# Both attentions with the values stationary, small reciprocals spread afterwards, and a negated k with a scaled minimum

## The chip, the cores and the metric

One of the cores of a Trainium2 chip runs the whole program. The metric is the device time of one execution in microseconds (us): 3941.79 us is the median of three runs of the kernel before (3940.18 to 3948.78).

## The reference

Eight sequences of 512 tokens of width 512, fp32. A cross-attention block, then two layers, each a local attention and a gated MLP.

```python
x = x + cross(layernorm(x), ctx, mask)         # 16 heads of 32, 77 keys
h = layernorm(x)                               # x + ffn(h), ffn of two layers:
for l in range(2):
    q, k, v = split(shift_token(h) @ wqkv[l])  # 8 heads of 64
    q, k = l2norm(q) * qs[l], l2norm(k) * ks[l]
    q, k = rotary_xpos(q, k)                   # tables of cos, sin and decay
    sim = 8 * q @ k.T                          # masked: keys i-256 .. i, within two windows
    h = h + softmax(sim) @ v @ wo[l]
    h = h + gated_mlp(layernorm(shift_token(h)))
out = x + h
```

## The kernel before

The program is five blocks, one after the other, with a barrier between: cross attention, local attention, MLP, local attention, MLP. Each keeps its weights on the chip and loops over the eight sequences, two per turn of the hardware loop (`over_sequences`). Projections are done as three matmuls on a high and a low part of each operand (`matmul3`, lines 19 to 21, fp32r); scores, transposes and weighted values are plain fp32 and each such matmul that isn't a transpose shows as two records in the trace.

Inside an attention block the order of work is written out by hand. A sequence is a row of steps t. In the local block (from line 592) there are 32 items, one for each of 4 query tiles q of 128 tokens and 8 heads h; a query tile sees 1, 2, 3 and 3 blocks of 128 keys. At step t TensorE does the scores of items t and t+1 (even t only, `scores`, line 863), the weighted values of item t-5 (`weighted_values`, line 883), the transposes of item t-3 (`transposed_probs`, line 869), and then the groups that the list `ORDER` names for this step: `q2`, `k3`, `v1'` and so on are projections (12 matmuls of 512 columns), `o0` to `o3` the output projections, `Th`, `Tq`, `Tk`, `To` groups of four transposes. A label with a prime belongs to the next sequence. Groups use two PSUM banks (`gen`) in turn, so a group waits until the one two before it has been read. VectorE does for each item the masked score with its row maximum (`tops`, line 1010) and the negated, scaled maximum (line 1013); ScalarE the exponential (line 937), which takes the norm of q as its scale; ScalarE and VectorE copy the transposed probabilities in turn (lines 943 and 1019). GpSimd turns q and k by the rotary tables and scales k (lines 778 to 794). After a query tile VectorE inverts the row sums (128x8, line 1024) and multiplies the output bank by them (line 1027), TensorE transposes the product (`To`, line 843), ScalarE takes its high part (line 929), VectorE the low part (line 984).

In these weighted values the transposed probabilities (128 columns) are the weights that are loaded, and the values (64 columns) stream. The cross block (from line 83) already has it the other way: v is loaded, 32 columns for each of four heads that write to four groups of 32 output partitions, and the probabilities stream (line 378). Its output comes out transposed, so the reciprocals must be transposed too: VectorE writes them 32 times over (128x512, `inverted`, line 528), TensorE transposes them (`Ti`, line 343), and `scaled` multiplies (line 536). `SPLIT_STEP` has ScalarE take the high part of the product ahead of that step's groups.

## Time and profile before

| | us |
|---|---|
| median of three runs | 3941.79 |
| profiled execution | 3941.23 |
| its span, first to last instruction | 3939.4 |
| TensorE busy (share of the span) | 3608.6 (92%) |
| VectorE busy | 1864.7 (47%) |
| ScalarE busy | 1301.5 (33%) |
| GpSimd busy | 863.9 (22%) |

In the span, the cross block lies at 0 to 599 us, the local attentions at 599 to 1457 and 2274 to 3130, and the MLPs behind each. In the rows below PE is TensorE's matmuls, PEld its weight loads, DVE VectorE, ACT ScalarE, POOL GpSimd; L883 is line 883 of the kernel.

### The profile page before, as it was taken

How to read it: one execution, taken by the hardware profiler on the slowest of the kernel's cores; microseconds unless marked ns; L12 is line 12 of the kernel's file. 1: busy time of each engine (PE TensorE's matmuls, PEld its weight loads, DVE VectorE, ACT ScalarE, POOL GpSimd, SP SyncE). 2: the span in 40 equal slices, each digit the busy share in tenths (PEclk: the TensorE clock that was granted, in tenths of full speed). 3: DMA queues.
4: the chain of work that ended last, by engine and by line, in shares of the span. 5: the costliest groups of instructions: out<-in, count | busy, mean ns of one | idle time of the engine just before them, and what ended most of it. 6: DMA issues, size and time to landing. Idle time of an engine off the chain costs nothing. (4 is left out here: it accounts for less than half of the span.)

```text
span 3939.4 us, 53652 instructions
## 1 busy us (share of the span) xinstructions
PE 3608.6 (92%) x18464; PEld 2788.8 (71%) x18464; DVE 1864.7 (47%) x4082; ACT 1301.5 (33%) x3076; POOL 863.9 (22%) x753
## 2 busy tenths in 40 slices
PE   7888886999999978999999969999999689999998
PEld 5666665777777756777777757777777577777776
DVE  5676674555555544333233255555555443333332
ACT  3444453444444431111111134444444311111111
POOL 1111104333233325000000043332333250000000
PEclk9999997999999988999999989999999899999999
DMA  2101102000000013000000020000000131111111
GB/s 77 66 34 43 59 33 85 20 23 22 23 22 22 12 44 88 27 28 27 27 27 27 11 84 20 23 22 23 22 22 12 46 86 27 27 27 27 27 31 18
DMA packets 105973, 137.06 MB, mean 35 GB/s; under 512 B 21994, under 2 KB 50650, under 8 KB 105708
## 3 DMA queue, kind: packets, MB, share of 16 engines
q1 hardware_dynamic: 101100, 125.29, 9.7%
q0 software_dynamic: 4608, 8.39, 1.4%
q8 instruction: 147, 2.41, 0.3%
q14 instruction: 118, 0.97, 0.1%
HBM read 83.33 MB, written 50.33 MB: 34 GB/s over the span
## 5 line engine op out<-in xcount | busy, mean ns | idle before, releaser
L19 PE MATMUL up_mlp<-hT_hi_mlp,w_hi_mlp 128*128 128x512 f32 (+1 forms) x1408 | 563.4, 400 | 17.9 <-DVE hT_lo_mlp L1363 11.0
L20 PE MATMUL up_mlp<-hT_lo_mlp,w_hi_mlp 128*128 128x512 f32 (+1 forms) x1408 | 560.9, 398 | 0.0
L21 PE MATMUL up_mlp<-hT_hi_mlp,w_lo_mlp 128*128 128x512 f32 (+1 forms) x1408 | 560.4, 398 | 0.0
L1371 DVE SCALAR_TENSOR_TENSOR u_mlp<-up_mlp,b_col_mlp,gelu_mlp 128x512 f32<-128x512 f32 (+1 forms) x176 | 132.1, 751 | 886.7 <-ACT gelu_mlp L1314 886.7
L1314 ACT ACTIVATE gelu_mlp<-up_mlp,b_col_mlp 128x512 f32<-128x512 f32 (+1 forms) x176 | 120.9, 687 | 1023.7 <-PE up_mlp L21 1023.6
L937 ACT ACTIVATE prob_att<-score_att,minus_top_att,rnorm_att 128x384 f32<-128x384 f32 (+2 forms) x512 | 320.4, 626 | 419.3 <-DVE minus_top_att L1013 408.4
L883 PEld LDWEIGHTS o_bank_att<-v_att,probT_att 128*128 128x128 f32 x2304 | 326.3, 205 | 114.6 <-issue 105.7
L1010 DVE CUSTOM_DVE_ANT_0 score_att<-s_bank_att,mask_att 128x384 f32<-128x384 f32 (+2 forms) x512 | 231.4, 452 | 264.4 <-PE s_bank_att L863 204.2
L883 PE MATMUL o_bank_att<-v_att,probT_att 128*128 128x64 f32 x2304 | 356.0, 287 | 0.1
L19 PE MATMUL gen_att<-w_hi_att,hT_hi_att 128*128 128x512 f32 x768 | 323.1, 421 | 35.8 <-ACT raw_att L922 19.0
L778 POOL TENSOR_TENSOR rot_cos_att<-raw_att,tab_att 128x512 f32<-128x512 f32 x128 | 164.2, 1283 | 850.0 <-ACT raw_att L922 850.0
L19 PEld LDWEIGHTS up_mlp<-hT_hi_mlp,w_hi_mlp 128*128 128x128 f32 (+1 forms) x1408 | 262.4, 186 | 94.7 <-DVE hT_lo_mlp L1363 14.5
L21 PEld LDWEIGHTS up_mlp<-hT_hi_mlp,w_lo_mlp 128*128 128x128 f32 (+1 forms) x1408 | 262.4, 186 | 69.8
L863 PE MATMUL s_bank_att<-kT_att,qT_att 64*128 64x384 f32 (+2 forms) x1024 | 266.7, 498 | 48.1 <-DVE top_att L1010 35.5
L20 PEld LDWEIGHTS up_mlp<-hT_lo_mlp,w_hi_mlp 128*128 128x128 f32 (+1 forms) x1408 | 262.6, 187 | 67.4
L20 PE MATMUL gen_att<-w_lo_att,hT_hi_att 128*128 128x512 f32 x768 | 308.2, 401 | 0.0
L21 PE MATMUL gen_att<-w_hi_att,hT_lo_att 128*128 128x512 f32 x768 | 307.8, 401 | 0.0
L19 PE MATMUL acc_mlp<-w_hi_mlp,u_hi_mlp 128*128 128x512 f32 (+1 forms) x704 | 281.8, 400 | 4.4 <-DVE u_lo_mlp L1375 4.4
L20 PE MATMUL acc_mlp<-w_lo_mlp,u_hi_mlp 128*128 128x512 f32 (+1 forms) x704 | 279.3, 397 | 0.0
L21 PE MATMUL acc_mlp<-w_hi_mlp,u_lo_mlp 128*128 128x512 f32 (+1 forms) x704 | 277.6, 394 | 0.0
L869 PE MATMUL t_bank_att<-ident,prob_att 128*128 128x128 f32 x1152 | 230.1, 293 | 0.0
L863 PEld LDWEIGHTS s_bank_att<-kT_att,qT_att 64*128 64x128 f32 x1024 | 109.3, 202 | 138.4 <-DVE top_att L1010 69.7
(152 smaller groups left out, 6268.5 us busy)
## 6 DMA issues: line engine op xcount, KB each, us to landing
z_att<-z SPq DMA_DIRECT2D x16, 1024.0 KB, 5.6
y<-z_att SPq DMA_DIRECT2D x64, 256.0 KB, 2.0
y_mlp<-y SPq DMA_DIRECT2D x16, 1024.0 KB
w_raw_mlp<-in_L_ffn_w_dram SPq DMA_DIRECT2D x60, 256.0 KB, 3.5
x_cross<-in_x_dram SPq DMA_DIRECT2D x8, 1024.0 KB, 5.8
out_dram<-x_cross SPq DMA_DIRECT2D x32, 256.0 KB, 2.1
z<-z_cross SPq DMA_DIRECT2D x32, 256.0 KB, 2.1
z<-y_mlp SPq DMA_DIRECT2D x32, 256.0 KB, 2.2
```

Source lines behind the costliest of these rows:

```text
L19: pe.matmul(out, lhs_hi, rhs_hi, start=first, stop=False)
L20: pe.matmul(out, lhs_hi, rhs_lo, start=False, stop=False)
L21: return pe.matmul(out, lhs_lo, rhs_hi, start=False, stop=last)
L778: pool.tensor_tensor(rot_cos[:, m, :].rearrange("p (h d) -> p h d", d=DH), raw[:, m, :].rearrange("p (h d) -> p h d", d=DH), tab[:, 2 * m, ...
L863: pe.matmul(s_bank[i % 2][:, 0:N], qT[rows, h // 2, q * P:(q + 1) * P], kT[rows, h // 2, (q + 1) * P - N:(q + 1) * P], start=True, stop=Tr ...
L869: mm = pe.transpose(t_bank[i % 2][:, b * P:(b + 1) * P], prob[:, i % 4, b * P:(b + 1) * P], ident[:, :])
L883: mm = pe.matmul(o_bank[q % 2][:, h * DH:(h + 1) * DH], probT[:, i % 2, b * P:(b + 1) * P], v[:, q + 1 - blocks + b, h * DH:(h + 1) * DH], ...
L937: act.activation(prob[:, i % 4, 0:N], score[:, i % 2, 0:N], ACT.Exp, bias=minus_top[:, i % 4:i % 4 + 1], scale=rnorm[:, q, h:h + 1], accum ...
L1010: dve.tensor_tensor_reduce(score[:, i % 2, 0:N], s_bank[i % 2][:, 0:N], mask[:, KEYS - N:KEYS], 1.0, -3e38, ALU.add, ALU.max, top[:, i % 4 ...
L1314: act.activation(gelu[0:r, :], bank[pair_of(p, place(c, after == 0)) + 1][0:r, :], ACT.Gelu, bias=b1_col[0:r, 1, c:c + 1]).then_inc(gelu_d ...
L1371: dve.scalar_tensor_tensor(out=u[0:r, :], in0=bank[pair_of(p, place(c, last))][0:r, :], scalar=b1_col[0:r, 0, c:c + 1], in1=gelu[0:r, :], ...
```

## The change

- Cross block: `inverted` writes only 128x16 reciprocals, and a new function `spread` on GpSimd writes each 32 times over. `spread(n, 0)` stands in GpSimd's order before `add_bias`, 1 and 2 behind it, 3 before the second result's root.
- Local block: the values are the weights (64 columns for each of two heads, to output partitions 0 to 63 and 64 to 127) and the probabilities stream (128 columns). Two heads are done together, at even steps. The reciprocals are made as 128x8, copied 64 times over by VectorE, transposed by TensorE (`Ti`), copied to SBUF by ScalarE; VectorE multiplies the transposed output by them, ScalarE and VectorE take its high and low part. There is no `To`, and `ORDER` is written anew. `probT` has four buffers in place of two.
- Local scores: the tables of k are negated, the mask is +1e30, and one VectorE instruction gives (score + mask) * rnorm and its row minimum, which is the bias of the exponential with the scale -1. The instruction of line 1013 is gone.

```diff
-                dve.reciprocal(inverse[:, q % 2, :].rearrange("p (h d) -> p h d", d=DH),
-                               total[:, q % 2, :].unsqueeze(2).to_broadcast([P, HEADS, DH])).then_inc(inverse_done, 1)
+                dve.reciprocal(reciprocal[:, q % 2, :], total[:, q % 2, :]).then_inc(reciprocal_done, 1)
+            def spread(n, q):                                                # GpSimd, cross
+                pool.wait_ge(reciprocal_done, n * J + (q + 1))
+                wait_alone(pool, consts, oT_done, n * J + (q + 1))
+                pool.tensor_scalar(inverse[:, q % 2, :].rearrange("p (h d) -> p h d", d=DH),
+                                   reciprocal[:, q % 2, :].unsqueeze(2).to_broadcast([P, HEADS, DH]), 1.0, 1.0,
+                                   ALU.mult, ALU.mult).then_inc(inverse_done, 1)
 # local block
-    ORDER = [(0, "Tq1"), (0, "Tk1"), (1, "q2"), (3, "v2"), (5, "k2"), (7, "q3"), (9, "Tq2"), (9, "k3"),
-             (11, "Tk2"), (15, "To0"), (17, "o0"), (17, "v3"), (18, "Tq3"), (18, "Tk3"), (22, "To1"),
-             (24, "Th0'"), (24, "o1"), (24, "Th1'"), (24, "Th2'"), (26, "Th3'"), (26, "q0'"), (28, "k0'"),
-             (30, "To2"), (31, "q1'"), (32, "o2"), (33, "Tq0'"), (33, "v0'"), (34, "Tk0'"), (37, "k1'"),
-             (38, "To3"), (38, "v1'"), (40, "o3")]
+    ORDER = [(0, "Tq1"), (0, "Tk1"), (1, "q2"), (3, "v2"), (5, "k2"), (7, "q3"), (9, "Tq2"), (9, "k3"),
+             (11, "Tk2"), (12, "Ti0"), (15, "v3"), (18, "Tq3"), (18, "Tk3"), (19, "o0"), (20, "Ti1"),
+             (24, "Th0'"), (25, "Th1'"), (25, "Th2'"), (26, "Th3'"), (26, "q0'"), (27, "o1"), (28, "k0'"),
+             (28, "Ti2"), (31, "q1'"), (33, "Tq0'"), (33, "v0'"), (34, "Tk0'"), (35, "o2"), (36, "Ti3"),
+             (37, "k1'"), (38, "v1'"), (41, "o3")]
 # weighted_values, TensorE
-                    mm = pe.matmul(o_bank[q % 2][:, h * DH:(h + 1) * DH], probT[:, i % 2, b * P:(b + 1) * P],
-                                   v[:, q + 1 - blocks + b, h * DH:(h + 1) * DH], start=(b == 0), stop=(b == blocks - 1))
+                    for e in range(2):
+                        mm = pe.matmul(o_bank[q % 2][e * DH:(e + 1) * DH, m * P:(m + 1) * P],
+                                       v[:, q + 1 - blocks + b, (2 * m + e) * DH:(2 * m + e + 1) * DH],
+                                       probT[:, (i + e) % 4, b * P:(b + 1) * P], start=(b == 0), stop=(b == blocks - 1))
-                    if LAG_PV <= t < ITEMS + LAG_PV:
-                        weighted_values(n, t - LAG_PV)
+                    if LAG_PV < t <= ITEMS + LAG_PV and t % 2 == 0:
+                        weighted_values(n, t - LAG_PV - 1)
 # ScalarE
+            def split(n, q):
+                act.wait_ge(oT_done, n * J + (q + 3))
+                act.activation(oT_hi[:, q % 2, :, :], oT[:, q % 2, :].rearrange("p (k t) -> p k t", k=K), ACT.Copy)\
+                   .then_inc(oT_hi_done, 1)
+                    if t > HEADS and t % HEADS == HEADS - 1:
+                        split(n, t // HEADS - 1)
 # VectorE
-                dve.tensor_tensor_reduce(score[:, i % 2, 0:N], s_bank[i % 2][:, 0:N], mask[:, KEYS - N:KEYS], 1.0, -3e38,
-                                         ALU.add, ALU.max, top[:, i % 4:i % 4 + 1]).then_inc(top_done, 1)
-                dve.wait_ge(top_done, n * ITEMS + (i + 3))
-                dve.scalar_tensor_tensor(out=minus_top[:, i % 4:i % 4 + 1], in0=top[:, i % 4:i % 4 + 1], scalar=-1.0,
-                                         in1=rnorm[:, q, h:h + 1], op0=ALU.mult, op1=ALU.mult).then_inc(minus_top_done, 1)
+                dve.tensor_tensor_reduce(score[:, i % 2, 0:N], s_bank[i % 2][:, 0:N], mask[:, KEYS - N:KEYS],
+                                         rnorm[:, q, h:h + 1], 3e38, ALU.add, ALU.min, low[:, i % 4:i % 4 + 1])\
+                   .then_inc(low_done, 1)
+                dve.reciprocal(reciprocal[:, q % 2, :], total[:, q % 2, :]).then_inc(reciprocal_done, 1)
+                wait_alone(dve, consts, reciprocal_done, n * J + (q + 1))
+                dve.tensor_copy(inverse[:, q % 2, :].rearrange("p (h d) -> p h d", d=DH),
+                                reciprocal[:, q % 2, :].unsqueeze(2).to_broadcast([P, HEADS, DH])).then_inc(inverse_done, 1)
+                    if HEADS < t <= ITEMS + 1 and t % HEADS == 1:
+                        inverted(n, t // HEADS - 1)
+                    if t > HEADS and t % HEADS == 6:
+                        scaled(n, t // HEADS - 1, after)
+                    if t > HEADS and t % HEADS == 0:
+                        split(n, t // HEADS - 2)
```

## Rows read from the trace of the kernel before

**Rows 1.** The page: busy us and share of the span, instructions.

```profile
PE 3608.6 (92%) x18464; PEld 2788.8 (71%) x18464; DVE 1864.7 (47%) x4082; ACT 1301.5 (33%) x3076; POOL 863.9 (22%) x753
```

**Rows 2.** Busy time by stage: stretch, length, engines (instructions), clock, DMA share, GB/s.

```profile
0.00:599.00 599.00, 503.68 (x3296) 367.63 (x3296) 395.47 (x650) 265.68 (x787) 82.53 (x134) 0.94 0.15 53
599.00:1457.00 858.00, 787.69 (x4288) 605.69 (x4288) 460.43 (x1252) 379.17 (x932) 306.49 (x233) 0.93 0.08 26
2274.00:3130.00 856.00, 783.61 (x4288) 603.46 (x4288) 459.78 (x1252) 383.31 (x935) 306.63 (x234) 0.93 0.08 26
```

**Rows 3.** TensorE's waits: us in total, times, longest us.

```profile
PE s_bank_cross L359 <- ACT prob_cross L435: 55.9, 37, 6.8
PE s_bank_att L863 <- DVE top_att L1010: 35.5, 34, 2.1
```

**Rows 4.** Timeline of PE, local stage: start us, us, instructions, [idle before].

```profile
1029.92 0.78 PE L883 MATMUL o_bank_att<-v_att,probT_att 128*128 128x64 f32 x6
1030.53 0.50 PE L869 MATMUL t_bank_att<-ident,prob_att 128*128 128x128 f32 x3
1030.96 0.92 PE L863 MATMUL s_bank_att<-kT_att,qT_att 64*128 64x384 f32 x4
1031.81 0.88 PE L883 MATMUL o_bank_att<-v_att,probT_att 128*128 128x64 f32 x6
```

**Rows 5.** Timeline of PE, cross stage.

```profile
303.04 0.64 PE L378 MATMUL o_bank_cross<-probT_cross,v_cross 77*32 77x128 f32 x16
303.61 1.10 PE L368 MATMUL t_bank_cross<-ident,prob_cross 128*77 128x128 f32 x8
304.47 0.48 PE L19 MATMUL gen_cross<-w_hi_cross,oT_hi_cross 128*128 128x512 f32 x1
```

**Rows 6.** Groups by line and shape: count, busy us, mean ns, idle before and releasers.

```profile
L883 PE MATMUL o_bank_att<-v_att,probT_att 128*128 128x64 f32 x2304 | 356.0, 287 | 0.1
L1013 DVE SCALAR_TENSOR_TENSOR minus_top_att<-top_att,rnorm_att 128x1 f32<-128x1 f32 x512 | 168.4, 329 | 17.9
L1024 DVE RECIPROCAL inverse_att<-total_att 128x8 f32<-128x8 f32 x64 | 12.5, 195 | 0.0
L280 POOL TENSOR_TENSOR x_cross<-x_cross,bo_row_cross 128x512 f32<-128x512 f32 x32 | 39.6, 1267 | 53.1 <-DVE hn_cross L481 53.1
L1226 POOL TENSOR_SCALAR w_hi_mlp<-w_raw_mlp 128x512 fp32r<-128x512 f32 x20 | 13.9, 693 | 0.0
```

**Rows 7.** Timeline of VectorE around a stall of the scores.

```profile
977.33 0.42 DVE L1010 CUSTOM_DVE_ANT_0 score_att<-s_bank_att,mask_att 128x256 f32<-128x256 f32 x1 [2.00 <-PE s_bank_att L863]
977.79 1.12 DVE L1013 SCALAR_TENSOR_TENSOR minus_top_att<-top_att,rnorm_att 128x1 f32<-128x1 f32 x1
980.66 0.41 DVE L1010 CUSTOM_DVE_ANT_0 score_att<-s_bank_att,mask_att 128x256 f32<-128x256 f32 x1
```

**Rows 8.** Busy time in five short stretches, columns as in rows 2.

```profile
981.00:992.00 11.00, 10.87 (x45) 8.06 (x45) 7.00 (x24) 5.41 (x15) 5.38 (x4) 0.53 0.00 1
854.00:866.00 12.00, 12.00 (x49) 8.66 (x47) 4.83 (x16) 4.28 (x15) 2.55 (x2) 0.80 0.23 86
1165.00:1177.00 12.00, 11.87 (x64) 9.04 (x65) 5.76 (x23) 6.49 (x19) 2.64 (x3) 1.00 0.32 102
955.00:1059.00 104.00, 98.03 (x535) 75.73 (x533) 56.90 (x156) 46.57 (x116) 37.71 (x30) 0.93 0.07 21
350.00:377.00 27.00, 22.86 (x198) 16.08 (x187) 23.19 (x34) 17.73 (x57) 5.40 (x5) 0.94 0.01 2
```

**Rows 9.** Timeline of all engines, end of a sequence in the local stage.

```profile
1053.71 0.68 DVE L984 TENSOR_TENSOR oT_lo_att<-gen_att,oT_hi_att 128x512 fp32r<-128x512 f32 x1
1054.75 0.39 PE L19 MATMUL gen_att<-w_hi_att,oT_hi_att 128*128 128x512 f32 x1
1054.95 0.60 ACT L924 ACTIVATE v_att<-gen_att 128x512 f32<-128x512 f32 x1 [2.65 <-PE gen_att L21]
1058.55 0.60 PE L863 MATMUL s_bank_att<-kT_att,qT_att 64*128 64x128 f32 x4 [0.85 <-DVE z_att L987]
```

**Rows 10.** Timeline of PE, starts of two later sequences in the local stage.

```profile
1063.45 0.75 PE L19 MATMUL gen_att<-w_hi_att,hT_hi_att 128*128 128x512 f32 x1 [2.94 <-ACT qT_att L927]
1165.13 0.66 PE L839 MATMUL gen_att<-ident,turned_att 128*128 128x128 f32 x4 [1.15 <-POOL turned_att L794]
```

**Rows 11.** Timeline of VectorE and PE around a reciprocal of the cross stage.

```profile
351.13 3.34 DVE L528 RECIPROCAL inverse_cross<-total_cross 128x512 f32<-128x512 f32 x1
355.94 0.79 PE L359 MATMUL s_bank_cross<-k_diag_cross,qT_cross 128*128 128x308 f32 x2 [1.49 <-ACT prob_cross L435]
```

More of the change, by code:

```diff
@@ L901, in _ @@
             pe.sem_inc(t_done, 4)
+            for e in range(2):
+                pe.sem_inc(probT_done[e], 1)
             pe.wait_ge(edge_zero, 2)
@@ L975, in consume @@
                 kind, j, n, p = parsed(label, n, p)
[L976 to L977 removed]
+                src = gen[g % 2]
                 if kind == "Th":
```

106 lines of the change are left out of this document (55 added, 51 removed).

## The prediction

> **What bounds the kernel now.** I read the page first: TensorE is busy 92% of the span, the next engine half of that [rows 1]. Then the busy time by stage: the change touches the cross block (599 us) and the two local attentions (858 and 856 us), and in a local stage TensorE is busy 788 of 858 us, at a granted clock of 0.93, while VectorE has 460 and ScalarE 379 [rows 2]. So a local stage is TensorE's work end to end, with small gaps. The waits name the gaps that the change can reach: scores that wait for VectorE's row maximum, 35.5 us over both stages, and in the cross block scores that wait for the exponentials, 55.9 us [rows 3]. I price everything for one sequence of the local stage, about 104 us [rows 8], and multiply by 16 (8 sequences, 2 layers).
>
> **Local: the weighted values.** For an item with three key blocks the trace has six records, and the next instruction of TensorE starts 0.61 us after the first (1029.92 to 1030.53) [rows 4]. Two items cost 1.22 us. The new form exists in the cross block: 16 records of 128 streamed columns in 303.04 to 303.61, 0.57 us [rows 5]. One after another they can't fit: the transposes behind them stream as many columns each, and eight take 0.86 us (303.61 to 304.47), 0.108 us each [rows 5]. So four run side by side, one for each group of output partitions: four rounds of 0.108 = 0.43, and 0.14 for leaving the arrangement. Entering it I cost at nothing: nearly every burst stands behind scores, which use half the rows and pay for their own change of arrangement (0.85 us for four records of 384 columns) in both kernels [rows 4]. With two heads in two groups of 64, a pair with three blocks has 12 records in six rounds: 6 x 0.108 + 0.14 = 0.79 us, against 1.22, a gain of 0.43. With two blocks: before I scale the burst, 2 x 0.41; after 4 x 0.108 + 0.14 = 0.57, a gain of 0.25. With one block 2 x 0.2 against 0.36, 0.04. There are 8, 4 and 4 such pairs in a sequence: 3.4 + 1.0 + 0.2 = 4.6 us at full clock. Part of the stage runs at the lower clock (0.93 on average [rows 2]): 5.0 us. Bounds: if the two heads do not overlap, 12 records cost 1.30 + 0.14, 0.2 dearer than now, and so for all 16 pairs, about +3.4 us a sequence; if the rounds hide the switching, 2.2 more is gained, -7.4. The cross block's row is the same shape of instruction, so I take -5.0.
>
> The Trainium skill (TensorE: Matmul & The Clock Gate, the table under Why this matters for your kernels) gives 2.38x for three column tiles, not 3x. By its ratio of 0.79, an estimate, a round of two would be dearer and the gain some 1.7 us a sequence smaller. The trace here has the four tiles of rows 5 at nearly full overlap, so this stays outside the sum.
>
> **Local: VectorE's work.** 32 instructions of line 1013 go, 329 ns each on average, and some take 1.12 us [rows 6, 7]: 10.5 us of VectorE per sequence. Added are four copies 128x512 (no row shows one; VectorE's other passes of 512 take about 0.7 [rows 9], the lower bound is a reciprocal's 0.2 [rows 6], the upper 0.7 plus the 1.0 by which line 1013 is stretched at times), so +0.8 to +6.8 us; I take 3. The rest of a tile's finish has as many passes as before. VectorE falls from 57 us of 104 [rows 8] to about 50 and is hidden behind TensorE. The pointer in place of the constant 1.0 in the score instruction I cost at nothing (lower bound 0, upper 0.1 us for 32 items, hidden in the same slack unless at a stall). What does count is the chain: at 977.33 a maximum, then 1.12 us of line 1013, then other work, and only at 980.66 the next maximum, for which scores had been waiting about 2 us [rows 3, 7]. Without line 1013 that wait is shorter by about 1.1 us; that is -1.1 per sequence (bounds 0 and -2.1). And it is this gap that the half clock follows: 981 to 992 ran at 0.53 with TensorE busy 10.87 of 11 us [rows 8]. At full clock the same work needs 6, though VectorE's 7.0 us stand in that stretch. I give the loss of this spell an even chance, worth 3: -1.6.
>
> The Trainium skill (SBUF — State Buffer, SBUF: two separate sides) says that VectorE and GpSimd share a port pair as an exclusive lock, held for a whole instruction, in VectorE's two-port modes too. The stretched 1.12 us of line 1013 agrees. By that rule each new copy may wait for a GpSimd pass and hold up one in return, an estimate of 1.3 us each on VectorE; the sum keeps my 3 us of slack use.
>
> **Local: the new order.** `o3` is now alone at the end, at step 41. TensorE's last group before it is `v1'` at step 38. ScalarE's `split` of tile 3 stands at step 39, behind the copy of `v1'`. So behind the last matmul of `v1'`: 0.2 us until the copy (its start, 1054.95, against 1054.75, when `o3` starts now without a wait), 0.5 for the copy until the next can start, 0.6 for the high part, then VectorE's low part 0.68, and two handovers of 0.1: TensorE stands for 2.2 us [rows 9]. Before, `v1'` itself covered this. Every second sequence now has a wait of 1.15 us for GpSimd's k, which disappears in it; the others have 2.94 us of waiting at the loop's turn, which starts later by the whole 2.2 [rows 10]. Mean: +1.65. A gap of this length has been followed by a lower clock: after 854, 12 us at 0.80 behind a long gap, and 1.00 in the sequence with 1.15 only [rows 8, 10]. That is 2.4 us of work lost there; I add 1.5 (bounds 0 and 4). `Th1'` and `Th2'` no longer have `o1` between them and `Th0'`, so `Th2'` waits for a bank that ScalarE and VectorE empty in 0.6 + 0.7 us, with about 0.9 of TensorE's work beside it: +0.4. `Ti` replaces `To`, four transposes for four.
>
> Sum: -5.0 - 1.1 - 1.6 + 1.65 + 1.5 + 0.4 = -4.15 us a sequence, times 16 = -66 us.
>
> **Cross: the reciprocals.** Four per sequence take 3.34 us each on VectorE; 128x16 takes 0.2 by the row of 128x8 [rows 6, 11]. GpSimd's spread lies between 0.69 (one input, 512 elements) and 1.27 (two) [rows 6], near the first; it stands behind short work at step 6 and behind `add_bias` at step 10, and the transposes that wait for it come four steps later, so it is hidden, and GpSimd has 83 us of 599 [rows 2]. Is the 3.1 us saved per reciprocal on the path? The first one is: the minimum queues behind it, the exponential behind that, and TensorE stands 1.49 us [rows 11]. In the stretch 350 to 377, which holds the first two and a part of the third, VectorE is busy 23.2 of 27 us, ScalarE 17.7, TensorE 22.9 at a clock of 0.94 [rows 8]. Without 2 x 3.1 VectorE has 17, and TensorE at full clock 21.5 is what is late next: the stretch can't fall by more than 5.5, and TensorE's visible gaps there are about 4. I take -4; the other two reciprocals lie beside projections and give nothing. 8 x -4 = -32 us (bounds -8 and -44). The long waits at a sequence's start, 6.8 us at most and the larger part of the 55.9 [rows 3], have another cause and stay.
>
> **Total.** -66 - 32 = -98 us on the profiled execution's 3941.2 us, which lies 0.6 under the median: 3843 us.
>
> **Rivals.**
> (a) TensorE stops being the bound in the steps without projections. For: in the new form an item of three blocks needs about 1.2 us of TensorE, and ScalarE's exponential and half a copy some 1.05. Against: ScalarE is busy 47 of 104 us [rows 8]. If half of the 5.0 is lost and neither the 1.1 nor the 1.6 comes, a local sequence goes by -2.5 + 3.55 of added waits = +1.05, +17 in all, and with the cross block's -32 the time is 3926.
> (b) The spell of half clock goes in all sequences, and none comes at the end: -5.0 - 2.1 - 3 + 1.65 + 0.4 = -8.05, times 16 = -129, with -40 in the cross block 3772.
> (c) The other sign: the clock. A sparser TensorE is granted the lower clock more often; the place is the end of each local sequence, where the new gap meets that at the start of the next, and the 16 steps behind it. TensorE has 788 x 0.93 = 733 us of work at full clock in a stage [rows 2]; the new form leaves 733 - 8 x 4.6 = 696, and 8 x 2.05 = 16 us of added waits. A stage is slower than before once 696 / clock + 16 exceeds 788, below a mean clock of 0.90; with the cross block's -32 the kernel is, below 0.88. At 0.85 a stage has 819 + 16 against 788: +47 each, with -32 that is 4003 us.
> (d) The two heads' matmuls run one behind the other: +3.4 + 1.65 + 0.4 + 1.5 - 1.1 - 1.6 = +4.25 a sequence, +68, less 32: 3977.
>
> **How the numbers follow.** Forecast 0.72, (a) 0.11, (b) 0.08, (c) 0.06, (d) 0.03. The range has to take in the overlap's bounds and the clock, and reaches from (b) most of the way to (a): 3765 to 3915. A measurement of this kernel tells 0.2%, 8 us, from no change. Faster by more: the forecast, (b), and most of (a), 0.89; the same 0.03; slower (c), (d) and a tail, 0.08.
>
> **What would show it.** Records of the weighted values that start in twos, six rounds in 0.65 us; if they start one after another, (d). The gap before `o3` behind ScalarE's high part and VectorE's low part, about 2.2 us in 16 places, and the clock behind it. The wait of scores for the minimum below 20 us in all, with or without a half-clock spell behind it. In the cross block a stretch between two starts of sequences that is 4 us shorter, with ScalarE without its 2 us waits. The prediction is wrong if the local stages aren't each 25 to 45 us shorter, or if the copies and GpSimd's passes stretch each other until VectorE is what scores wait for.

## The result and the profile after

The changed kernel takes 3895.98 us (3891.69 to 3906.38) against 3941.98 of the kernel before on the same chip: the ratio is 0.9884, interval 0.9864 to 0.9903, or 46 us less. The forecast was 3843, 98 us less. So the sign was right and the size was half: the cross block gave what was forecast, the two local blocks together gave about 15 us in place of 66.

The page of the kernel after, busy time and share of the span (3889.8 us), as in [rows 1]:

```profile
PE 3532.6 (91%) x18464; PEld 2637.5 (68%) x18464; DVE 1712.2 (44%) x3634; ACT 1287.9 (33%) x3140; POOL 895.8 (23%) x785
```

Busy time by stage, columns as in [rows 2]; the stretches are the cross block and the two local attentions.

```profile
0.00:568.30 568.30, 490.88 (x3296) 358.86 (x3296) 303.60 (x650) 264.65 (x787) 101.90 (x166) 0.96 0.16 56
568.30:1416.40 848.10, 753.92 (x4288) 533.55 (x4288) 429.64 (x1028) 372.97 (x964) 313.07 (x233) 0.94 0.08 27
2224.10:3075.50 851.40, 757.33 (x4288) 535.48 (x4288) 429.48 (x1028) 376.86 (x967) 313.33 (x233) 0.93 0.08 27
```

Cross: 599 to 568.3. Local: 858 to 848.1 and 856 to 851.4. The two MLPs together took 4.4 us less, with the same code. TensorE's busy time did fall by 34 and 26 us in the local stages, but the stages fell by 10 and 5: the rest came back as idle time. The waits name it. In [rows 3] scores waited 35.5 us for VectorE's maximum, 2.1 at most, and nothing of note waited ahead of `o3`. After:

```profile
PE s_bank_att L875 <- DVE low_att L1033: 65.3, 50, 2.9
...
PE gen_att L19 <- DVE oT_lo_att L1060: 40.1, 16, 3.1
...
PE gen_att L852 <- POOL turned_att L807: 17.4, 9, 7.7
PE gen_att L19 <- ACT qT_att L946: 12.2, 8, 3.7
...
PE gen_att L834 <- DVE hT_lo_att L1007: 10.6, 16, 0.7
```

The second line is the gap before `o3`, which was forecast. The first was to fall below 20 us and nearly doubled. Fifty waits over 16 sequences are three in each: one of 2.8 us and two of 0.6. Here is the large one, first on TensorE:

```profile
1046.21 0.70 PE L875 MATMUL s_bank_att<-kT_att,qT_att 64*128 64x256 f32 x2
1049.70 1.22 PE L875 MATMUL s_bank_att<-kT_att,qT_att 64*128 64x256 f32 x2 [2.80 <-DVE low_att L1033]
```

and on VectorE:

```profile
1045.21 0.48 DVE L1033 CUSTOM_DVE_ANT_0 score_att<-s_bank_att,mask_att,rnorm_att 128x256 f32<-128x256 f32 x1 [1.50 <-PE s_bank_att L875]
...
1045.87 0.68 DVE L1021 TENSOR_REDUCE sumsq_att<-square_att 128x8 f32<-128x512 f32 x1
1046.46 1.38 DVE L1023 TENSOR_TENSOR rot_sin_att<-raw_att,tab_att 128x256 f32<-128x256 f32 x1
1047.77 1.48 DVE L1024 TENSOR_TENSOR rot_sin_att<-raw_att,tab_att 128x256 f32<-128x256 f32 x1
1049.17 0.47 DVE L1033 CUSTOM_DVE_ANT_0 score_att<-s_bank_att,mask_att,rnorm_att 128x256 f32<-128x256 f32 x1
```

and beside it on GpSimd:

```profile
1046.30 1.26 POOL L797 TENSOR_TENSOR turned_att<-rot_cos_att,rot_sin_att 128x512 f32<-128x512 f32 x1
1047.52 1.44 POOL L791 TENSOR_TENSOR rot_cos_att<-raw_att,tab_att 128x512 f32<-128x512 f32 x1
```

Between two minima stand the sum and the two sine products of `k3`. Each product takes 1.4 to 1.5 us here and ends 0.3 us after a pass of GpSimd ends (the passes end at 1046.30 + 1.26 = 1047.56 and 1047.52 + 1.44 = 1048.96). In the kernel before the most stretched instruction at this place was line 1013 (1.12 us, [rows 7]), and these are the instructions behind it:

```profile
978.84 0.28 DVE L1019 COPY probT_att<-t_bank_att 128x128 f32<-128x128 f32 x1
979.04 0.67 DVE L998 TENSOR_REDUCE sumsq_att<-square_att 128x8 f32<-128x512 f32 x1
979.63 0.77 DVE L1000 TENSOR_TENSOR rot_sin_att<-raw_att,tab_att 128x256 f32<-128x256 f32 x1
980.33 0.41 DVE L1001 TENSOR_TENSOR rot_sin_att<-raw_att,tab_att 128x256 f32<-128x256 f32 x1
```

Line 1013 is gone, and the wait was not gone with it: the two sine products have it now, 1.38 and 1.48 us where they took 0.77 and 0.41. From one minimum to the next it was 3.33 us (977.33 to 980.66) and is 3.96 (1045.21 to 1049.17). Over the whole kernel, groups of line 1023 and 1024 (lines 1000 and 1001 before); the last figure ahead of the second bar is the mean in ns. Before:

```profile
L1000 DVE TENSOR_TENSOR rot_sin_att<-raw_att,tab_att 128x256 f32<-128x256 f32 x128 | 113.2, 884 | 0.0
...
L1001 DVE TENSOR_TENSOR rot_sin_att<-raw_att,tab_att 128x256 f32<-128x256 f32 x128 | 55.1, 431 | 0.0
```

and after:

```profile
L1023 DVE TENSOR_TENSOR rot_sin_att<-raw_att,tab_att 128x256 f32<-128x256 f32 x128 | 121.8, 952 | 0.0
...
L1024 DVE TENSOR_TENSOR rot_sin_att<-raw_att,tab_att 128x256 f32<-128x256 f32 x128 | 72.2, 564 | 0.0
```

The spell of half clock behind the gap, 981 to 992 at 0.53 in [rows 8], is still there (a granted clock of 0.50, the lower level of 1.2 GHz), and a second row shows the clock back at full:

```profile
1049.70:1059.70 10.00, 9.99 (x37) 7.12 (x38) 3.19 (x11) 5.04 (x15) 5.19 (x4) 0.50 0.01 2
1059.70:1064.00 4.30, 4.26 (x24) 2.22 (x23) 1.68 (x5) 1.57 (x4) 0.00 (x0) 1.00 0.01 4
```

**The ledger.** I took each local sequence apart by the starts of TensorE's instructions: from one start to the next, less idle time, is the work of the first; work in a half-clock stretch counts half, and the other half stands in a line of its own. Means over 16 sequences, us; e5 and e7 to e9 are experiments below.

| us a sequence | before | after | e5 | e8 | e7 | e9 |
|---|---|---|---|---|---|---|
| weighted values | 15.6 | 10.2 | 10.3 | 15.7 | 10.3 | 15.7 |
| scores | 14.0 | 15.2 | 15.2 | 14.6 | 15.5 | 14.2 |
| transposes of probabilities | 8.2 | 8.8 | 8.9 | 8.3 | 8.9 | 8.4 |
| projections | 46.3 | 47.2 | 47.3 | 46.2 | 47.4 | 46.3 |
| other transposes | 7.7 | 7.6 | 7.6 | 7.7 | 7.5 | 7.5 |
| lost to the half clock | 6.3 | 5.5 | 2.6 | 5.5 | 2.0 | 2.3 |
| idle | 7.7 | 10.5 | 9.1 | 7.5 | 7.8 | 5.5 |
| sum | 105.9 | 105.0 | 101.0 | 105.6 | 99.4 | 100.0 |

After less before, from unrounded figures: work -2.9, clock -0.9, idle +2.8. That is -0.9 a sequence, -15 us in all, which is what the two stages lost. The clock's line is the least certain: in the trace of e1, whose local blocks are those of the kernel before, it is 5.8 in place of 6.3. The profiled execution of e5 was the slowest of its five, 3837.52 us, that of e7 the slowest of its four, 3806.37.

### The profile page after: what moved, and what is told of

The parts are those of the page before. It is cut to its first block and busy times, and to the rows that moved or that the text cites. A ratio compares the mean times of both kernels' runs of the same rounds, so it can differ in the third digit from the quotient of the medians.

```text
span 3889.8 us, 54150 instructions
## 1 busy us (share of the span) xinstructions
PE 3532.6 (91%) x18464; PEld 2637.5 (68%) x18464; DVE 1712.2 (44%) x3634; ACT 1287.9 (33%) x3140; POOL 895.8 (23%) x785
## 5 line engine op out<-in xcount | busy, mean ns | idle before, releaser
L19 PE MATMUL up_mlp<-hT_hi_mlp,w_hi_mlp 128*128 128x512 f32 (+1 forms) x1408 | 562.1, 399 | 15.5 <-DVE hT_lo_mlp L1400 11.3
L963 ACT ACTIVATE prob_att<-score_att,low_att 128x384 f32<-128x384 f32 (+2 forms) x512 | 274.6, 536 | 463.2 <-DVE low_att L1033 402.6
L1033 DVE CUSTOM_DVE_ANT_0 score_att<-s_bank_att,mask_att,rnorm_att 128x384 f32<-128x384 f32 (+2 forms) x512 | 260.4, 513 | 353.4 <-PE s_bank_att L875 257.8
L791 POOL TENSOR_TENSOR rot_cos_att<-raw_att,tab_att 128x512 f32<-128x512 f32 x128 | 174.0, 1360 | 825.5 <-ACT raw_att L941 825.4
L19 PE MATMUL gen_att<-w_hi_att,hT_hi_att 128*128 128x512 f32 x768 | 331.5, 432 | 27.7 <-ACT qT_att L946 12.2
L875 PE MATMUL s_bank_att<-kT_att,qT_att 64*128 64x384 f32 (+2 forms) x1024 | 276.7, 476 | 70.8 <-DVE low_att L1033 65.3
L19 PEld LDWEIGHTS up_mlp<-hT_hi_mlp,w_hi_mlp 128*128 128x128 f32 (+1 forms) x1408 | 261.6, 186 | 92.1 <-DVE hT_lo_mlp L1400 15.1
L882 PE MATMUL t_bank_att<-ident,prob_att 128*128 128x128 f32 x1152 | 213.5, 300 | 0.0
L899 PEld LDWEIGHTS o_bank_att<-probT_att,v_att 128*64 128x64 f32 x2304 | 125.5, 141 | 118.5 <-issue 109.0
L19 PEld LDWEIGHTS gen_att<-w_hi_att,hT_hi_att 128*128 128x128 f32 x768 | 152.7, 199 | 69.7 <-ACT qT_att L946 16.4
```

Source lines behind the costliest of these rows:

```text
L19: pe.matmul(out, lhs_hi, rhs_hi, start=first, stop=False)
L791: pool.tensor_tensor(rot_cos[:, m, :].rearrange("p (h d) -> p h d", d=DH), raw[:, m, :].rearrange("p (h d) -> p h d", d=DH), tab[:, 2 * m, ...
L875: pe.matmul(s_bank[i % 2][:, 0:N], qT[rows, h // 2, q * P:(q + 1) * P], kT[rows, h // 2, (q + 1) * P - N:(q + 1) * P], start=True, stop=Tr ...
L882: mm = pe.transpose(t_bank[i % 2][:, b * P:(b + 1) * P], prob[:, i % 4, b * P:(b + 1) * P], ident[:, :])
L899: mm = pe.matmul(o_bank[q % 2][e * DH:(e + 1) * DH, m * P:(m + 1) * P], v[:, q + 1 - blocks + b, (2 * m + e) * DH:(2 * m + e + 1) * DH], p ...
L963: act.activation(prob[:, i % 4, 0:N], score[:, i % 2, 0:N], ACT.Exp, bias=low[:, i % 4:i % 4 + 1], scale=-1.0, accum_out=total[:, q % 2, h ...
```

## The experiments

The kernel before took 3944.56 us beside e1 to e3, 3941.82 beside e4 to e7, 3945.72 beside e8 to e10 and 3941.56 beside e11 and e12. Ratios are to it.

**e1: the cross block alone.** The kernel before with the changed cross block.

> The cross block as in the changed kernel, the two local attentions as before. The cross stage of the changed kernel ended 30.7 us earlier (568.3 against 599.0). Theory: this is the reciprocals alone, and nothing of it is given back later: 3911 (-31). Rival: the later stages start at another phase of the clock's spells and take some back or add to it: anything from -20 to -40, with the local stages changed by more than 3 us each though their code is the same.

3914.52 us, ratio 0.9924 (0.9910 to 0.9937), 30 us less. The cross stage takes 571.1 us. The waits for the exponentials fell from 55.9 to 42.9 us (43.1 in the changed kernel), and the 128x16 reciprocal takes 243 ns, the spread 617 ns, hidden. That is the theory within 4 us; but the local stages, 858 and 856 us before, were each 3 to 4 us shorter here with the same code, by the clock, so a few us between two kernels need no other cause.

**e2: the negated k and the scaled minimum alone.** The kernel before with these edits of the local block:

```diff
-                dve.tensor_tensor_reduce(score[...], s_bank[...], mask[...], 1.0, -3e38, ALU.add, ALU.max, top[...])
-                dve.wait_ge(top_done, n * ITEMS + (i + 3))
-                dve.scalar_tensor_tensor(out=minus_top[...], in0=top[...], scalar=-1.0, in1=rnorm[...], ...)
+                dve.tensor_tensor_reduce(score[...], s_bank[...], mask[...], rnorm[:, q, h:h + 1], 3e38, ALU.add, ALU.min, low[...])
```

> Cross block and weighted values as before; only the tables of k are negated and line 1013 is gone, with the scaled minimum. Theory A (VectorE's lock on the port is passed on): the wait that line 1013 took behind a GpSimd pass is taken by the next instruction with two SBUF inputs, so the wait of the scores stays near 2 us at the same place and the kernel gains little, 0 to -15 us. Theory B, that of the prediction: the chain is 1.1 us shorter in each of 16 sequences and half of the half-clock spells go: -18 to -45. Theory C: the row pointer makes the score instruction 62 ns dearer (613 against 551 ns) and this outweighs the rest: +5 to +15.

3944.43 us, ratio 0.9998 (0.9989 to 1.0007): nothing. 512 instructions of VectorE, 168 us of its time, are gone, and the time does not move. The wait of scores went from 35.5 to 49.2 us, the large gap from 2.04 to 2.74 us, and the two sine products from 884 and 431 to 1014 and 563 ns. Theory A, at its lower edge, except that the gap did not stay near 2 us but grew. This is the cleanest view of the failed step.

**e3: everything but that.** The changed kernel with the maximum and line 1013 put back.

> The changed kernel, but k not negated, the maximum with the constant scale and line 1013 back in place. If theory A of the run before holds, this is about as fast as the changed kernel (3896, within 10 us). If the negated k was worth what was forecast, it is 18 to 45 us slower (3914 to 3941). If the pointer costs more than line 1013, it is faster than 3890.

3915.11 us, ratio 0.9920 (0.9907 to 0.9934), the time of e1. So the stationary values alone gave nothing over the cross block: weighted values fell to 10.2 us a sequence as in the changed kernel, and idle time rose to 11.2. The scores waited 52.7 us, `o3` 39.9. The minimum, worth nothing by itself in e2, is worth 14 us (by the two ratios) to 19 us (3915 to 3896) on top of this, so theory A's "within 10 us" did not hold here, and of the 43 us that the prediction gave the chain and its spell a third or a little more came. The gain does not come from the scores, which wait longer (52.7 to 65.3 us): e3's projections wait 11.0 us for `raw`, where the changed kernel has no such wait, and 21.8 us for ScalarE's copies of turned q, where it has 12.2. The parts don't add.

**e4: the last split earlier.** The changed kernel, with ScalarE's `split` of tile 3 ahead of the copy of `v1'` (step 38) and VectorE's at step 39.

```diff
+                    if t == 38:
+                        split(n, 3)          # ScalarE, ahead of the groups of the step
+                    if t == 39:
+                        split(n, 3)          # VectorE
```

> The changed kernel, with the split of tile 3 a step earlier: ScalarE takes the high part at step 38 ahead of the copy of v1', VectorE the low part at step 39. The gap before o3 is 2.4 us in 16 sequences, 40 us in all. Theory (the gap is on the path): 3896 - 38 = 3858, and less if half-clock spells behind it go too. Rival (what follows is bound by GpSimd's k, and by the turn of the loop): TensorE only waits later, for turned k or at the next scores, and half or less comes back: 3877 to 3890.

3874.55 us, ratio 0.9833 (0.9820 to 0.9847), 21 less than the changed kernel: near the rival, 17 above the theory. The wait of `o3` fell from 40.1 to 21.1 us, but the one for GpSimd's turned q and k rose from 17.4 to 34.2: TensorE reaches the next sequence's start sooner and stands there. The cover that the prediction subtracted for this wait (1.15 us in every second sequence) is real, and is given back here. By the same ledger the 21 us are about half idle time (0.6 a sequence) and half clock (0.6).

**e5: k3's sums one step later.** The changed kernel; VectorE's `sums_and_sines` of `k3` at step 11 in place of 10.

```diff
-                        if label[0] in "qk":
+                        if label[0] in "qk" and label != "k3":
                             sums_and_sines(label, n, p, n)
+                    for g, label in groups(t - 2, after):
+                        if label == "k3":
+                            sums_and_sines(label, n, p, n)
```

> The changed kernel, with VectorE's sums and sines of k3 one step later, behind the minimum for which scores wait 2.8 us once a sequence (45 us in all). Theory (the place of the two sines ahead of that minimum is the cause): the wait goes, 3896 - 35 = 3861, and the half-clock spell behind it is gone or shorter, which may add 10 to 30 us to that. Rival (VectorE is simply late there): the wait moves by one pair of scores and at most 10 us are gained.

3825.86 us (3814.84 to 3837.52), ratio 0.9696 (0.9683 to 0.9709): 70 less than the changed kernel, twice what was expected. The gap falls from 2.80 to 1.24 us:

```profile
942.40 1.48 DVE L1024 TENSOR_TENSOR rot_sin_att<-raw_att,tab_att 128x256 f32<-128x256 f32 x1
943.81 0.47 DVE L1033 CUSTOM_DVE_ANT_0 score_att<-s_bank_att,mask_att,rnorm_att 128x256 f32<-128x256 f32 x1
```

```profile
944.34 1.43 PE L875 MATMUL s_bank_att<-kT_att,qT_att 64*128 64x256 f32 x4 [1.24 <-DVE low_att L1033]
```

The product is as stretched as before (1.48 us), but one minimum more now stands ahead of it, so less of it is waited for. In this trace the two local stages are 62 us shorter, 3.9 a sequence: the idle time gives 1.4, the clock 2.9 (5.5 to 2.6, the ledger), and the work cost 0.4 more.

```profile
573.00:1395.60 822.60, 739.79 (x4288) 523.84 (x4288) 425.31 (x1028) 371.42 (x964) 313.56 (x234) 0.96 0.08 27
2206.20:3020.60 814.40, 732.29 (x4288) 518.41 (x4288) 424.90 (x1028) 375.53 (x967) 313.80 (x233) 0.97 0.08 28
```

These are its two local stages; the clock is 0.96 and 0.97 against 0.94 and 0.93.

**e6: e4 and e5 together.**

> Both of these edits. If the two waits are independent, their gains add up: near 3896 - 73 = 3823, what the forecast of the changed kernel would have been without its two missed terms. If they share their cause or their cover, it lies nearer to the better of the two.

3822.68 us, ratio 0.9707 (0.9693 to 0.9720). It hit the number of the first expectation (3823) by luck: e5 had given 70 where 35 was expected, and on top of it the early split adds nothing clear of the noise (3 us less by the medians, a ratio that is 0.001 higher than e5's), where it gave 21 alone. So the second expectation, near the better of the two, is what came. `o3` waits 21.1 us as in e4, and turned q and k are waited for 34.2.

**e7: small passes on GpSimd.** The changed kernel, where GpSimd's product by the cosine, its sum and its scaling of k work on 64 of 512 columns; the rotation of seven of the eight heads is left out.

> The changed kernel, with GpSimd's three rotary passes in the local block on 64 columns in place of 512: the rest of turned k and q keeps a constant, so the rotation of seven heads is left out. The instructions and waits stay. Theory (GpSimd's passes stretch VectorE's sines by 1.0 us each and this makes the 2.8 us wait): sines at 0.42 us throughout, that wait below 1 us, 3896 - 30 to -50. Rival (the sines' own work, and their place, is enough): the wait stays above 1.5 us and the gain is below 15 us.

3799.89 us, ratio 0.9638 (0.9623 to 0.9652), 96 less than the changed kernel. The sine products take 418 and 420 ns on average and none above 0.55 us, and the gap falls from 2.80 to 0.77. This shows that GpSimd's passes are what stretches VectorE. The size was twice what I expected, by the clock again (5.5 to 2.0). Not every instruction of VectorE was stretched. Mean ns with the passes and without: the sine products 952 and 564 against 418 and 420, the low part of the split 912 against 684, the copy of the reciprocals 648 against 447. All of these read only SBUF. The minima (613 and 614 at 384 columns), the copies of probabilities (555 and 557) and the product of a tile (682 and 683) read PSUM and kept their times; so did the sum (681 and 682), though it reads only SBUF too.

**e8: the kernel before with e5's edit.**

> The kernel before, whole, with one edit: VectorE does the sums and sines of k3 one step later (step 11, not 10), as in e5. The question is whether e5's gain belongs to the changed kernel alone. Theory: in the kernel before the gap at step 12 (2.04 us) came from the same work of GpSimd, with line 1013 taking one of the two stretches; moved one step, the gap falls to about 1.2, the half-clock spell behind it mostly goes, and the kernel gains 30 to 60 us: 3885 to 3910. Then the change, on top of this placement, is worth the 60 to 80 us that lie between that and e5's 3826. Rival 1: before, the gap stays, since line 1013 still stands in the way: gain under 10 us, 3932 or more, and e5's -70 is a gain that only the change makes possible. Rival 2: before gains as much as after or more (70 us and up, below 3872): the change then is worth its 46 us in either placement.

3936.76 us, ratio 0.9966 (0.9953 to 0.9980), 9 to 13 us less; rival 1 in its size. Its reason was only half right, for the gap did fall: the longest wait of scores is 1.1 us.

```profile
PE s_bank_att L863 <- DVE top_att L1010: 32.6, 66, 1.1
```

The wait was cut into shorter ones (66 in place of 34) with nearly the same sum, and the half clock mostly stayed, 5.5 us a sequence against 6.3, with 845 us for the first local stage and 864 for the second:

```profile
600.10:1445.40 845.30, 775.89 (x4288) 595.84 (x4288) 459.16 (x1252) 379.58 (x932) 306.48 (x234) 0.95 0.08 27
2261.80:3126.10 864.30, 794.26 (x4288) 609.84 (x4288) 461.12 (x1252) 383.97 (x935) 306.27 (x233) 0.92 0.08 26
```

What follows for the change: in this placement it is worth 3826 against 3937, 111 us (107 by the two ratios), against 46 in the placement that it came with. It also follows that the length of the gap by itself does not decide the clock. These are the 16 gaps at step 12, and the half-clock time behind them, of which half is lost:

| | gap, us | followed by half clock | mean of one spell, us | in all, us |
|---|---|---|---|---|
| before | 2.0 | 16 of 16 | 9.6 | 153 |
| after | 2.8 | 16 of 16 | 7.4 | 119 |
| e2 | 2.7 | 16 of 16 | 9.6 | 153 |
| e8 | 1.1 | 16 of 16 | 7.2 | 116 |
| e5 | 1.2 | 8 of 16 | 3.4 | 27 |
| e7 | 0.8 | none | | 0 |

The stretches of e5 and e8 differ in more than this gap: in e8 two gaps of 0.4 us stand ahead of it, 4.1 and 1.8 us earlier, and e5 has none of that size there. No run separates the two.

**e9: the kernel before with e7's edit.** The same part of the rotation is left out.

> The kernel before, whole, with e7's edit: GpSimd's rotary product by the cosine, its sum and its scaling of k work on 64 of 512 columns; the rotation of seven of the eight heads is left out. Theory: what the change took from TensorE was given away because VectorE and GpSimd stretch each other. Without these passes the contention is gone in both kernels, and the change should be worth what was forecast of it: e7's 3800 stands against 3890 to 3910, so this kernel gains 30 to 50 us on the kernel before. Rival: the kernel before gains about as much from the smaller passes as the changed one did (90 us or more, below 3855); then contention is not what hides the change's gain, and the change is worth about 46 us with it or without it.

3847.78 us, ratio 0.9753 (0.9740 to 0.9766), 98 less than the kernel before, so the rival: GpSimd's three passes cost the kernel before as much as the changed one (98 and 96 us). That is not contention alone: with the small passes TensorE no longer waits for turned q and k either (27.2 us before, 17.4 after), though it waits longer for their copies (6.3 to 26.3, and 12.2 to 26.0). Without the passes the change is worth 48 us (45 by the two ratios), not 98. There the half clock is down to a third in both (2.3 and 2.0), and what the change gives in the local blocks is work -2.6 and idle +2.3 a sequence. Of this idle time `o3` has 1.9 (3.4 to 33.4 us) and the scores 1.1 (15.1 to 32.9), the hidden state's low part 0.6; less waiting for `raw` and others gives 1.3 back. So contention made the gap at step 12 grow, but it isn't what hid the gain: that is the new waits and the dearer neighbours of the weighted values, which are there without it.

**e10: the copy on ScalarE.** e6, with the 128x512 copy of the reciprocals done by ScalarE.

```diff
-                dve.tensor_copy(inverse[...], reciprocal[...].to_broadcast([P, HEADS, DH])).then_inc(inverse_done, 1)
+                        act.activation(inverse[...], reciprocal[...].to_broadcast([P, HEADS, DH]), ACT.Copy)\
+                           .then_inc(inverse_done, 1)
```

> e6 (early split, k3's sums later) with the 128x512 copy of the reciprocals on ScalarE in place of VectorE, in the same step. Theory: the clump on VectorE at steps 16/17 and 24/25 (low part of the split, two minima, reciprocal, copy of 0.65 us) causes two gaps of about 0.6 us a sequence; ScalarE has 0.6 us to spare there and no shared port. The two gaps go to 0.2 or less, -0.8 us a sequence, 13 us in all, and a little more by the clock: 3800 to 3812. Rival: ScalarE's exponential of the next item queues behind the copy and the transposes wait for it: same time within 6 us or slower, with PE's wait for ACT's prob_att or probT_att where VectorE's was.

3845.88 us, ratio 0.9755 (0.9738 to 0.9772): 23 us slower than e6 (19 by the two ratios), and neither expectation. The theory fell at its first step, because the gaps of 0.6 stayed: they don't come from the copy. Timeline of VectorE in e10 with one of the gaps, and then of TensorE:

```profile
863.73 0.56 DVE L1048 COPY probT_att<-t_bank_att 128x384 f32<-128x384 f32 x1 [1.11 <-PE t_bank_att L882]
864.21 0.68 DVE L1060 TENSOR_TENSOR oT_att<-o_bank_att,inverseT_att 128x512 f32<-128x512 f32 x1
864.81 0.61 DVE L1041 CUSTOM_DVE_ANT_0 score_att<-s_bank_att,mask_att,rnorm_att 128x384 f32<-128x384 f32 x1
```

```profile
863.95 0.91 PE L875 MATMUL s_bank_att<-kT_att,qT_att 64*128 64x384 f32 x2
865.48 0.91 PE L875 MATMUL s_bank_att<-kT_att,qT_att 64*128 64x384 f32 x2 [0.62 <-DVE low_att L1041]
```

The product of the tile (0.68 us) stands with the copy of probabilities between two minima. The loss of 23 is, by the same ledger, 0.7 of clock, 0.4 idle and 0.4 in both kinds of transposes a sequence. ScalarE's copy stands ahead of its high part of the next sequence's hidden state (0.61 us at 870.71, line 980, the high part only at 871.22), which fits later transposes; why the clock falls more often is open.

**e11: the product one step later.** The changed kernel, `scaled` of VectorE at steps 15, 23, 31 and 38.

> The changed kernel with one edit: VectorE's product of a tile (scaled) stands one step later for the first three tiles, at steps 15, 23 and 31, behind that step's minimum; the last stays at 38. In the changed kernel it stands at step 14 and 22 together with a copy of probabilities, between two minima, and in the traces so far (after, e6, e10) the scores of the second head at steps 17 and 25 start 0.6 us late; where the second head's scores start late, they also run by themselves, 0.43 us, in place of 10 ns behind the first head's. Theory: the two gaps of 0.6 go, and 0.4 each of overlap comes back: -1.0 to -2.0 us a sequence, -16 to -32: 3865 to 3880. Rival 1: the split of ScalarE, in the same step, now waits for the product, and exponentials wait behind it: the gap moves and the time stays within 6 us of 3896. Rival 2: the clock takes it: the gaps go, but the half-clock share rises, with the same time.

3890.00 us, ratio 0.9876 (0.9861 to 0.9891), 6 less than the changed kernel and not clear of it, for the two intervals overlap: the size of the rivals, but not their reasons (idle time fell by 0.6 a sequence, the half clock did not move). In the trace one of the two gaps is gone, exactly:

```profile
PE s_bank_att L875 <- DVE low_att L1033: 55.4, 34, 2.9
```

16 waits and 9.9 us less. The one at step 25 was the product's. The one at step 17 has the same form, but it is VectorE's low part of the split that stands between the minima there, as the changed kernel shows at 1063.29:

```profile
1062.95 0.42 DVE L1040 COPY probT_att<-t_bank_att 128x256 f32<-128x256 f32 x1
1063.29 0.68 DVE L1060 TENSOR_TENSOR oT_lo_att<-oT_att,oT_hi_att 128x512 fp32r<-128x512 f32 x1
1063.89 0.61 DVE L1033 CUSTOM_DVE_ANT_0 score_att<-s_bank_att,mask_att,rnorm_att 128x384 f32<-128x384 f32 x1
```

The overlap of the two heads' scores did not come back: scores cost 15.2 us a sequence as in the changed kernel.

**e12: all three edits.** e6 with e11's edit.

> e6 (early split of the last tile, k3's sums later) with e11's edit as well. Theory: the gaps are separate ones, so the third edit takes another 16 to 32 us off e6's 3823: 3791 to 3807. Rival: with the largest gap gone already, what is left is set by other waits and the third edit gives less than 8 us here.

3811.05 us (3810.42 to 3817.38), ratio 0.9675 (0.9661 to 0.9688), 12 less than e6: between the two expectations. It is the fastest kernel here that does all the work, 131 us below the kernel before and 85 below the changed one. What still waits in it:

```profile
PE gen_att L852 <- POOL turned_att L807: 34.1, 16, 7.8
PE s_bank_att L875 <- DVE low_att L1035: 30.1, 34, 1.3
...
PE gen_att L19 <- DVE oT_lo_att L1062: 21.0, 16, 3.1
```

## Why the prediction came out as it did

A local sequence was forecast at -4.15 us and came to -0.9. Two steps failed. The first is "without line 1013 that wait is shorter by about 1.1 us": scores wait 1.9 us longer. The second is that the matmuls beside the weighted values keep their cost: they take 2.7 us more. Together that is 5.7 us the wrong way; a larger gain of the weighted values themselves (0.8 more than forecast), less waiting elsewhere (1.1) and a little more from the clock (0.4) gave back a part. By time, 46 us against 98.

**What bounds the kernel**: right. TensorE is still busy 91%, and every result above is read from its waits, its work and its clock.

**Cross, -32**: right in size, and only partly in its terms. The stage lost 30.7 us, and e1, which has this part alone, 30. The forecast was of gaps closed; TensorE's idle time there fell by 17.9 us (599 - 503.68 to 568.3 - 490.88), and the other 12.8 are busy time at a higher clock (0.94 to 0.96).

**Weighted values, -5.0**: the mechanism is right and its own term a little small, the neighbours are wrong. TensorE's timeline of the changed kernel:

```profile
1070.55 0.92 PE L875 MATMUL s_bank_att<-kT_att,qT_att 64*128 64x384 f32 x4
1071.40 0.66 PE L899 MATMUL o_bank_att<-probT_att,v_att 128*64 128x128 f32 x8
1071.98 0.55 PE L882 MATMUL t_bank_att<-ident,prob_att 128*128 128x128 f32 x3
...
1073.22 1.56 PE L875 MATMUL s_bank_att<-kT_att,qT_att 64*128 64x384 f32 x4
1074.71 0.88 PE L899 MATMUL o_bank_att<-probT_att,v_att 128*64 128x128 f32 x12
1075.52 0.87 PE L882 MATMUL t_bank_att<-ident,prob_att 128*128 128x128 f32 x6
```

A pair with three blocks takes 0.81 us (1074.71 to 1075.52; forecast 0.79), with two blocks 0.58 (forecast 0.57). The records start in twos, and the mean distance is 55 ns. Rival (d) is out. Weighted values fell by 5.4 us a sequence at full clock (forecast 4.6). But "entering it I cost at nothing" and leaving the neighbours as they were is the step that failed. Projections cost 0.9 more, transposes of probabilities 0.6 more, scores 1.2 more; 2.9 is left of 5.4, where 4.6 was forecast.

For the projections, the first record behind them is a weighted value in 22 cases of the first stage, 0.32 us after the last projection, where it had been 0.24; that is a third of the 0.9. About half is a distance of 242 ns in place of 239 between one projection record and the next, for which I have no reason; the rest is that two more runs of projections a sequence end at scores, which start 0.33 us behind. The transposes behind weighted values start 203 ns after them, 112 before, which the ledger counts under weighted values. The transposes' own 0.6 is mostly in the second one of a burst: it starts 151 ns behind the first, 116 before, and the later ones 109 in both; this is read from the records, and no experiment tests it.

For the scores, the two rows of `x4` above show it. The two heads' scores use different halves of the rows. In the first row they lie side by side, the second head 10 ns behind the first, 0.85 us until the next instruction; in the second the second head starts 0.65 us behind, 1.49. Both heads start together where the second bank's minimum is ready; where it is not, the second starts 0.5 us behind or later. Outside the half clock of the first local stage that was so for 33 of 64 pairs of three blocks after, and for 16 of 56 before, where 18 more started 0.15 to 0.4 us behind. TensorE got faster and meets VectorE's minimum more often; that this is the reason fits the waits, but only e11 touched it, and it did not bring the overlap back. This is a cost that no row of idle time shows.

The Trainium skill (TensorE: Matmul & The Clock Gate, the table under Why this matters for your kernels) gives 2.38x for three column tiles; that ratio was kept out of the sum. It is a figure for three tiles of 32, which no run here has. Its share of the ideal does not carry over to two tiles of 64 columns: 55 ns a record against 108 for one at a time is a factor of 1.96.

**The chain, -1.1**: wrong, and the first of the two steps that decided. The row of 1.12 us [rows 7] was read as the price of line 1013; it was the price of a place in the order of VectorE where GpSimd is at work. Without line 1013, k3's sine product has this wait. The gap went from 2.04 to 2.80, +0.8 in place of -1.1; e2 shows it alone (2.74, and a ratio of 0.9998), and e7 its cause. Line 1013 had taken 1.12 us here for work that takes 0.16 elsewhere (975.17 in the same trace), and the next instructions that a GpSimd pass can stretch were k3's products. The bounds that I gave, 0 and -2.1, did not hold it: I had bounded the wait from below by nothing gained, not by a loss. Two more waits of 0.6 us are new, from the low part of the split and the product of the tile between two minima (e11 shows the second; the first is read from the timeline). They are there in e7 too, without GpSimd's passes. The prediction had said that the rest of a tile's finish has as many passes as before; as many, but in other places. Scores wait 1.9 us a sequence longer in all (65.3 less 35.5, by 16).

The Trainium skill (SBUF — State Buffer, SBUF: two separate sides) says that the port pair which VectorE and GpSimd share is locked for the whole of an instruction. The trace agrees: the two products started 0.16 and 0.25 us after a pass of GpSimd and ended 0.3 us after its end, at 1.38 and 1.48 us against 0.42 without the passes. The rule was the warning: it speaks of every instruction of VectorE with two SBUF inputs or in a two-port mode, not of line 1013. The estimate of 1.3 us for each new copy was too high: they take 648 ns on average against 447 without the passes.

**The spell, -1.6, and the clock behind `o3`, +1.5**: together forecast at -0.1, and with the 0.4 between 4.6 and 5.0 at -0.5; measured -0.9, of which e1 shows 0.5 to be within what the same code does. The sum was close, the parts were not. The spell behind the gap of step 12 stayed in all 16 sequences, but 7.4 us long on average in place of 9.6, which is -1.1 of the -1.6, though the gap grew; e2, with a gap as long, kept the 9.6, and why it got shorter is open. All other half clock cost 0.2 a sequence more, where +1.5 was forecast for `o3` alone. That the spell can go is shown by e5, in whose trace the clock gives 46 of the 62 us that the local stages lose (2.9 by 16). The even chance was a fair price for it and a poor step: whether the spell goes was tied to the gap of step 12, and the gap did not go.

**`o3`, +1.65**: right in its gap, 2.4 us in 14 sequences and 3.1 in the last of each stage (forecast 2.2):

```profile
1122.03 0.50 PE L19 MATMUL gen_att<-w_hi_att,oT_hi_att 128*128 128x512 f32 x1 [2.42 <-DVE oT_lo_att L1060]
```

ScalarE's copy of `v1'` started at 1119.65, its high part at 1120.14, VectorE's low part at 1120.80, and that took 1.18 us, not 0.68, by GpSimd again. The row of 0.68 that the forecast used was a low part that reads PSUM (`gen`, line 984); the new one reads both its inputs from SBUF, and takes 912 ns on average where that one took 689. Less came back than forecast: the wait for GpSimd's turned q and k fell by 0.6 a sequence. On the other side the wait for `raw` (19.0 us before, 1.2 a sequence) is gone, which I had not seen. `Th2'`, +0.4: 0.6 to 0.7 us in each sequence (10.6 us in all for the hidden state's low part, 1.3 before), right to 0.2.

**The rivals.** (a) came nearest: its condition was that half of the 5.0 is lost and neither the 1.1 nor the 1.6 comes, and of that the first two are about what happened, though not by its reason, for it is VectorE and not ScalarE that TensorE waits for; its time, 3926, is 30 too high: by its terms work -2.5, clock +1.5 and idle +2.05 a sequence, where -2.9, -0.9 and +2.8 were measured, so it erred by the clock. (b) is what e5 and e12 approach with an edit that the change did not have. (c): the mean clock did not fall (0.94 and 0.93 against 0.93), it is out. The list of what would make the prediction wrong named both signs that were found, the local stages outside 25 to 45 us and the scores waiting for a VectorE that GpSimd stretches; they had been given too little chance.

## What to carry to other kernels

When a stretched instruction of VectorE lies beside a pass of GpSimd, ask what stands behind it: removing the instruction handed the wait to the next one that reads only SBUF with two inputs, and the remedy was to move that work away from what waits, one step here for 70 us. When one kind of matmul becomes faster, price its neighbours too: what it shares an arrangement with, and the pairs that ran side by side only because the engine feeding them kept up. When an operand moves from PSUM to SBUF, as in the new low part, look whether GpSimd works beside it. A gain by the clock is not the property of an edit: the same move of k3's sums gave 9 to 13 us before the change and 70 after it.

## What the runs showed of the hardware

- Two weighted-value matmuls of 64 output partitions each, plain fp32, overlap almost fully: 55 ns a record in twos, against 108 ns for one; leaving the arrangement costs about 0.1 us (203 ns to the first transpose, where it is 112 without a change).
- Scores of two heads on different halves of the rows start 10 ns apart where nothing waits: four records of 384 columns in 0.85 us, against 1.49 when the second head starts 0.65 us late.
- A row pointer in place of a constant costs VectorE's score instruction 62 ns at 384 columns (551 to 613).
- VectorE's products of 256 columns, 0.42 us, take up to 1.48 us beside a GpSimd pass of 512. Those of its instructions that read PSUM, and its sums over 512 SBUF columns (681 and 682), kept their times beside the same passes; the 128x512 copy in SBUF, also of one input, did not (447 to 648). GpSimd's three passes on 64 columns in place of 512 make the kernel before 98 us faster and the changed one 96.
- What decides whether a gap is followed by half clock, and for how long, stays open. Gaps of 2.0 us (before), 2.8 us (after) and 1.1 us (e8) were in 16 of 16 sequences, for 3 to 14 us; gaps of 1.2 us in e5 in 8 of 16, for 3.4 us each; gaps of 0.8 us in e7 in none.
